# First attention of a two-layer perceiver: the split keys are turned by a transposing transfer, and the work of a batch gets new places

## The edit

The 13 TensorE transposes and the two ScalarE copies of a batch go. SyncE issues instead one transposing transfer `k_turned <- k_split` for the batch after next, as soon as its low halves are made, and at the start of the next batch two plain transfers copy `k_turned` into `k_one` and the whole of `k_both`. Behind it in SyncE's order stand the second half of the maximum queries, which waits for it, and the shift row of the next batch. The maximum search waits for both placements at its first step. The tables of places all change: the rotation on GpSimd stands ahead of additions 2 and 1 (it was 5 and 4), the low halves ahead of 8 and 7 (12 and 7), the last values of a batch behind unit 7 of the next (1). In the preamble some row turns and copies are put in another order.

```diff
-TURN_U = (0, 3)
-VALUES_U = ({10: (0, 1, 2, 3), 13: (4,), 23: (5,), 24: (6, 7, 8), 25: (9, 10, 11)},
-            {9: (0,), 12: (1,), 17: (2, 3), 20: (4, 5), 22: (6,), 24: (7, 8), 25: (9, 10, 11)})
-LAST_VALUES_U = 1
-LAST_VALUES = ((12,), (12,))
-HOLD_U = (5, 7)
-SUMS_U = (7, 14)
-MAX_U = ((6, 9, 11, 15, 17, 19, 21, 24), (5, 8, 10, 13, 15, 19, 21, 23))
-INVERT_STEP = (2, 5)
+VALUES_U = ({9: (0, 1, 2, 3), 18: (4,), 23: (5, 6), 25: (7, 8, 9, 10)},
+            {12: (0, 1, 2), 15: (3,), 17: (4, 5), 19: (6, 7, 8), 25: (9, 10, 11)})
+LAST_VALUES_U = 7
+LAST_VALUES = ((11, 12), (12,))
+HOLD_U = (7, 8)
+SUMS_U = (4, 10)
+MAX_U = ((3, 6, 9, 11, 14, 16, 20, 23), (3, 7, 9, 12, 14, 16, 19, 21))
+INVERT_STEP = (2, 6)
 NORM_STEP = (3, 7)
-PRODUCT_STEP = (6, 8)
-QUERY_STEP = (4, 5)
+PRODUCT_STEP = (6, 3)
+QUERY_STEP = (4, 6)
 OUT_STEP = 7
-ROPE_K, KEY_LOW_K = (5, 4), (12, 7)
-KEY_HIGH_U = (21, 15)
-QUERY_U = (15, 18)
+ROPE_K, KEY_LOW_K = (2, 1), (8, 7)
+KEY_HIGH_U = (16, 6)
+QUERY_U = (13, 16)
...
+        k_turned = sb("k_turned", [P, KT, P], F16)
...
             def place_maximum_queries(n, j):
 
                 sp.wait_ge(query_high, 2 * ((n - j) // 2) + 2 if isinstance(n, int) else n - j + 2)
-                sp.dma_start(q_max[j][:, :, :], q_hi[:, j, :, :]).then_inc(q_max_placed[j], 16)
-
-            def place_key_highs(n, j, piece):
-
-                first, end = P * TURNS[piece][0], min(P * TURNS[piece][1], L)
-                sp.wait_ge(keys_turned, 2 * n + piece + 1)
-                sp.dma_start(k_one[j][0:DC, first:end], k_both[j][DC:P, first:end]).then_inc(k_one_placed[piece], 16)
+                sp.dma_start(q_max[j][:, 0:4, :], q_hi[:, j, 0:4, :]).then_inc(q_max_placed[j], 16)
+                if not (isinstance(n, int) and n < 2):
+                    sp.wait_ge(keys_turned, 16 * (n + 1))
+                sp.dma_start(q_max[j][:, 4:8, :], q_hi[:, j, 4:8, :]).then_inc(q_max_placed[j], 16)
+
+            def turn_keys(n):
+                sp.dma_start(k_turned[:, :, :], k_split[:, :, :, :].rearrange("p t a d -> p (t a d)"), transpose=True).then_inc(keys_turned, 16)
+
+            def place_keys(n, j):
+                turned = k_turned[:, :, :].rearrange("p t k -> p (t k)")
+                if isinstance(n, int) and n < 2:
+                    sp.wait_ge(keys_turned, 16 * (n + 1))
+                else:
+                    sp.wait_ge(score_ready, UNITS * (n - 1))
+                sp.dma_start(k_one[j][0:DC, :], turned[DC:P, 0:L]).then_inc(keys_placed, 16)
+                sp.dma_start(k_both[j][:, :], turned[:, 0:L]).then_inc(keys_placed, 16)
...
             def step(i):
                 for j in range(2):
                     b = 2 * i + j
                     if exists(b + 1):
-                        for piece in range(2):
-                            place_key_highs(b + 1, 1 - j, piece)
+                        if not (isinstance(b, int) and b == 0):
+                            place_keys(b + 1, 1 - j)
+                        sp.wait_ge(score_ready, UNITS * b + 1)
+                        place_queries(b + 1, 1 - j)
+                        if not (isinstance(b, int) and b == 0):
+                            sp.wait_ge(value_done, KT * b)
                         place_kv(b + 1, 1 - j)
-                        place_queries(b + 1, 1 - j)
-                    if exists(b + 4):
-                        load_next(b + 4, j)
...
                     if exists(b + 2):
+                        sp.wait_ge(key_low, b + 3)
+                        if exists(b + 4):
+                            load_keys(sp, b + 4, j)
+                        sp.wait_ge(keys_placed, 32 * (b + 2))
+                        if exists(b + 4):
+                            load_key_rest(sp, b + 4, j)
+                        turn_keys(b + 2)
                         place_maximum_queries(b + 2, j)
                     if exists(b + 1):
                         place_shift(b + 1, 1 - j)
...
-            def turned_copy(n, j, piece):
-                first, end = P * TURNS[piece][0], min(P * TURNS[piece][1], L)
-                act.wait_ge(turned_ready, 2 * n + piece + 1)
-                act.activation(k_both[j][:, first:end], w_bank[:, :].bitcast(F16)[:, 0:end - first], ACT.Copy).then_inc(keys_turned, 1)
...
-            def turn_keys(n, piece):
-
-                first, end = TURNS[piece]
-                if piece == 0:
-                    pe.wait_ge(key_low, n + 1)
-                else:
-                    pe.wait_ge(keys_turned, 2 * n + 1)
-                for t in range(first, end):
-                    last = pe.transpose(w_bank[:, :].bitcast(F16)[:, P * (t - first):P * (t - first) + P],
-                                        k_split[:, t, :, :].rearrange("p a d -> p (a d)"), ident16[:, :])
-                last.then_inc(turned_ready, 1)
...
-                    pe.wait_ge(q_max_placed[j], 8 * n + 8 * j)
-                if s < 2:
-                    pe.wait_ge(k_one_placed[s], 16 * (n + 1))
+                    pe.wait_ge(q_max_placed[j], 16 * n + 16 * j)
+                if s == 0:
+                    pe.wait_ge(keys_placed, 32 * (n + 1))
```

More of the change, by code:

```diff
@@ L27 @@
 KEY_HALVES = ((0, 801), (801, 1601))
-TURNS = ((0, 8), (8, KT))
 RING = 7
@@ L153, in part_one, with load_keys, load_key_rest, load @@
         CONSTS = 6
-        def load(sp, b, j):
+        def load_keys(sp, b, j):
             src = a["ctx"][bass.ds(b, 1), :, :].rearrange("a l d -> (a l) d")
             sp.dma_start(raw[j][:, 0:FULL_T, :], src[0:FULL_T * P, :].rearrange("(p t) d -> p t d", t=FULL_T)).then_inc(keys_in[j], 16)
+        def load_key_rest(sp, b, j):
+            src = a["ctx"][bass.ds(b, 1), :, :].rearrange("a l d -> (a l) d")
             sp.dma_start(raw[j][0:TAIL, FULL_T, :], src[FULL_T * P:L, :]).then_inc(keys_in[j], 16)
+        def load(sp, b, j):
+            load_keys(sp, b, j)
+            load_key_rest(sp, b, j)
         products = sb("products", [P, KT, 2, DC])
@@ L191, in part_one @@
         kc_kr = first.y_t[:, :, :].rearrange("p c (a d) -> p (c a) d", d=DC)
-        y_rest = sb("y_rest", [P, 2, GT, D])
-        y = [first.y[:, :, :], y_rest[:, 0, :, :], y_rest[:, 1, :, :], first.y[:, :, :]]
+        y_rest = sb("y_rest", [P, GT, D])
+        y = [first.y[:, :, :], y_rest[:, :, :], first.y[:, :, :], y_rest[:, :, :]]
         m_bank = [ctx.enter_context(nc.psum_tensor(f"m_bank{k}", [P, 1024], F32)) for k in range(2)]
@@ L205, in part_one @@
         kv_placed = sem("kv_placed")
-        turned_ready = sem("turned_ready")
         keys_turned = sem("keys_turned")
-        k_one_placed = [sem(f"k_one_placed{piece}") for piece in range(2)]
+        keys_placed = sem("keys_placed")
         q_max_placed = [sem(f"q_max_placed{j}") for j in range(2)]
@@ L271, in _, with place_query_highs, place_query_lows, place_queries @@
         def _(sp):
-            def place_queries(n, j):
+            def place_query_highs(n, j, part):
+                e, to = part
+                sp.dma_start(q_both[j][DC * to:DC * to + DC, HH * e:HH * e + HH, :], q_hi[DC * e:DC * e + DC, j, :, :]).then_inc(query_placed, 16)
+            def place_query_lows(n, j):
                 sp.wait_ge(query_low, 2 * ((n - j) // 2) + 2 if isinstance(n, int) else n - j + 2)
                 for e in range(2):
[L276 to L279, removed]
+                    sp.dma_start(q_shift[j][0:DC, HH * e:HH * e + HH, :], q_lo[DC * e:DC * e + DC, j, :, :]).then_inc(query_placed, 16)
+            def place_queries(n, j):
+                for part in ((0, 0), (0, 1), (1, 0), (1, 1)):
+                    place_query_highs(n, j, part)
+                place_query_lows(n, j)
             def place_kv(n, j):
@@ L298, in place_shift @@
                              shift_row[:, :]).then_inc(shift_placed, 16)
-            def load_next(n, j):
-                sp.wait_ge(products_made, n - 1)
-                load(sp, n, j)
             def step(i):
@@ L353, in _ @@
             sp.wait_ge(job_ready, 4)
+            sp.wait_ge(key_low, 1)
+            turn_keys(0)
             place_kv(0, 0)
-            for piece in range(2):
-                place_key_highs(0, 0, piece)
+            place_keys(0, 0)
             for piece in range(2):
                 place_first_queries(piece)
+            sp.wait_ge(key_low, 2)
+            sp.wait_ge(keys_placed, 32)
+            turn_keys(1)
+            place_keys(1, 1)
             place_maximum_queries(1, 1)
             place_queries(0, 0)
-            load_next(2, 0)
-            load_next(3, 1)
+            for n in range(2):
+                sp.wait_ge(products_made, n + 1)
+                load(sp, n + 2, n)
             place_shift(0, 0)
@@ L427, in query_copy @@
                     act.wait_ge(query_placed, QUERY_DMAS * 2 * tile)
-                    act.wait_ge(q_max_placed[1], 16 * tile)
+                    act.wait_ge(q_max_placed[1], 32 * tile)
                     if isinstance(tile, int) and tile == 1:
@@ L431, in query_copy @@
```

(40 more changed lines are left out.)

## What the kernel has to compute

```python
def _L0_xattn_ref(hidden_q, kv_c, Wq, w_kc_q, w_kc_kv, W_qr, W_kr, Wo):   # per batch: 64 x 256, 1601 x 64
    q_hk = (hidden_q @ Wq.T).reshape(b, s, H, K)                  # H = 16, K = 128
    q_big = jnp.einsum('bshk,hkq->bshq', q_hk, w_kc_q)
    kv_rope = kv_c * cos[None] + _rotate_half(kv_c) * sin[None]
    q_r = jnp.einsum('bshq,hqr->bhsr', q_big, W_qr)
    k_r = jnp.einsum('bld,hdr->bhlr', kv_rope, W_kr)
    scores = jnp.einsum('bhsr,bhlr->bhsl', q_r, k_r)
    attn = jax.nn.softmax(scores, axis=-1)
    ctx_c = jnp.einsum('bhsl,bld->bhsd', attn, kv_rope)
    ctx_lat = jnp.einsum('bhsd,hkd->bshk', ctx_c, w_kc_kv)
    return ctx_lat.reshape(b, s, H * K) @ Wo.T
...
x = x + _L0_xattn_ref(_layernorm(x, axis=-1), ctx_512, ...)
x = x + _L0_attn_ref(...); x = x + _L0_ffn_ref(...); x = x + _L1_xattn_ref(...)
x = x + _L1_attn_ref(...); x = x + _L1_ffn_ref(...)
```

## Baseline

| | before |
|---|---|
| time, median of 3 | 1729.53 us |
| profiled execution | 1733.22 us, span 1731.4 us |
| PE busy | 1657.8 us, 96% |
| POOL busy | 1093.4 us, 63% |
| DVE busy | 1093.1 us, 63% |
| ACT busy | 739.0 us, 43% |
| first attention, batch loop | about 76 to 1207 us of the span |
| granted TensorE clock, mean | 0.99 |

### One profiled run, no edit

How to read it: one execution, slowest core, us unless ns; L and a number is a source line. 1 busy time by engine, 2 the same in 40 slices (tenths; PEclk the granted TensorE clock), 3 DMA queues, 4 the chain that set the end, 5 groups by cost and what they waited for, 6 DMA issues and landing times. The chain is left out here.

```text
span 1731.4 us, 25774 instructions
## 1 busy us (share of the span) xinstructions
PE 1657.8 (96%) x8354; PEld 730.8 (42%) x8354; DVE 1093.1 (63%) x1755; ACT 739.0 (43%) x1369; POOL 1093.4 (63%) x484
## 2 busy tenths in 40 slices
PE   7799999999999999999999999999999999999998
PEld 7433332332423323233233332333655554656554
DVE  5457665676566756666567656659555567655676
ACT  2345545454455455454545545544323420324320
POOL 1189999999999999999999999993101200001200
PEclk9799999999999999999999999999999999999999
DMA  8131112111121111111111112100611100021000
GB/s 275 50 119 47 40 36 60 49 36 36 39 66 39 36 39 52 50 39 36 55 53 33 39 36 60 31 24 15 262 46 30 25 1 12 13 54 23 11 1 25
DMA packets 61563, 86.47 MB, mean 50 GB/s; under 512 B 20186, under 2 KB 48290, under 8 KB 60260
## 3 DMA queue, kind: packets, MB, share of 16 engines
q1 hardware_dynamic: 61508, 85.75, 16.7%
HBM read 44.43 MB, written 2.16 MB: 27 GB/s over the span
## 5 line engine op out<-in xcount | busy, mean ns | idle before, releaser
L415 POOL TENSOR_TENSOR shared<-shared 128x1024 f32<-128x1024 f32 x372 | 918.2, 2470 | 100.1 <-ACT shared L483 74.8
L555 DVE TENSOR_REDUCE maxes<-m_bank 128x1 f32<-128x801 f32 (+1 forms) x512 | 482.4, 984 | 383.9 <-PE m_bank L688 383.0
L483 ACT ACTIVATE shared<-s_bank 128x512 f32<-128x512 f32 (+1 forms) x832 | 474.4, 599 | 446.6 <-PE s_bank L709 433.1
L720 PE MATMUL v_bank<-shared,kv_both 128*64 128x512 f32 (+1 forms) x1664 | 407.9, 608 | 0.0
L706 PE MATMUL s_bank<-q_both,k_both 128*128 128x512 f16 (+1 forms) x832 | 324.3, 390 | 17.3 <-ACT shared L483 13.0
L709 PE MATMUL s_bank<-q_shift,k_one 65*128 65x512 f16 (+1 forms) x832 | 318.2, 383 | 1.6 <-DMA q_shift<-shift_row 1.6
L706 PEld LDWEIGHTS s_bank<-q_both,k_both 128*128 128x128 f16 (+1 forms) x832 | 81.1, 97 | 351.1 <-ACT shared L483 209.5
L1173 POOL TENSOR_TENSOR xs<-xs,xmax 128x512 f32<-128x512 f32 x32 | 33.4, 1043 | 257.8 <-DVE xmax L1392 257.8
L720 PEld LDWEIGHTS v_bank<-shared,kv_both 128*64 128x64 f32 (+1 forms) x1664 | 99.8, 136 | 203.8 <-issue 153.4
L688 PE MATMUL m_bank<-k_one,q_max 64*128 64x512 f16 (+2 forms) x512 | 131.4, 337 | 10.2 <-DVE maxes L555 8.9
L688 PE MATMUL m_bank<-k_both,q_max 64*128 64x512 f16 (+2 forms) x512 | 131.4, 337 | 0.0
(11 more groups left out here) (176 smaller groups left out, 1756.3 us busy)
## 6 DMA issues: line engine op xcount, KB each, us to landing
kv_both<-kv_next SPq DMA_DIRECT2D x32, 416.0 KB, 2.9
raw<-in_ctx SPq DMA_DIRECT2D x32, 384.0 KB
q_both<-q_hi SPq DMA_DIRECT2D x128, 64.0 KB, 2.0
wo<-in_wo SPq DMA_DIRECT2D x2, 2048.0 KB, 11.3
k_one<-k_both SPq DMA_DIRECT2D x32, 128.0 KB, 2.2
q_shift<-q_lo SPq DMA_DIRECT2D x64, 64.0 KB, 2.0
wide_k<-in_zeros SPq DMA_DIRECT2D x2, 2048.0 KB, 17.8
q_max<-q_hi SPq DMA_DIRECT2D x31, 128.0 KB, 2.1
```

The source lines that it names most:

```text
L415: pool.tensor_tensor(sums[j][0:rows(k), :, :], before[0:rows(k), :, :], probs[k % RING][0:rows(k), :, :], ALU.add).then_inc(sum_added, 1)
L483: act.activation(probs[k % RING][0:n_rows, half, :], s_bank[u % 2][0:n_rows, :], ACT.Exp).then_inc(exp_done, 1)
L555: dve.tensor_reduce(maxes[:, g, part:part + 1], m_bank[r][:, 0:end - first], AX.X, ALU.max).then_inc(max_taken, 1)
L720: last = pe.matmul(v_bank[DC * half:DC * half + DC, :], kv[j][0:rows(t), t, :], probs[t % RING][0:rows(t), half, :], start=(t == 0), stop= ...
```

## On the chip

New time over old: 0.9904, so faster.

The changed kernel takes 1712.84 us, the median of 4 runs (1710.79 to 1716.5), against 1729.14 us before (4 runs): a ratio of 0.9904, 95% interval 0.9893 to 0.9916, so 16.3 us faster. The prediction had 1696 us and 34 us of gain: the right sign, about half the size.

A forecast was written before the change was run, and what follows sets the result against it. TensorE and GpSimd were taken to fill the batch loop, GpSimd's 32.3 us a batch limiting the gain to 3 us. 1.3 us over 31 batches, 40 us, less 6 us gave about 34 us: 1696 us, range 1674 to 1732 us.

The forecast's parts named there:

- GpSimd can give back up to 3 us a batch, and its 2.6 us wait is the gain: Batch start: GpSimd's 32.3 us stay of 35.3; most of its 2.59 us wait closes, gaining 1.3 us a batch, 40 us.
- TensorE sheds 0.7 us of transposes, which lets it keep ahead: Batch loop: TensorE loses about 0.7 us of transposes a batch and so can keep ahead; no separate gain was priced.
- Both copies on ScalarE go, and the places change: Batch start: copies of 1.02 and 0.66 us and last values at unit 1 go; the rotation moves into GpSimd's gap.
- 6 us for new small waits in places that are all new: Changed places: 6 us taken off the 40 us gain for new small waits, leaving about 34 us.
- The placing transfers at the start of a batch may hold up the first maximum search: Batch start: transfers land in 2.9 us, unit 3 comes some 2 us in; TensorE's wait there reduces the gain.
- If the transposing transfer takes 12 us, the shift row is late: SyncE's order: at 12 us or more, each batch start waits about 4 us, costing 124 us; kernel about 1820 us.

## Looking back

### Why the prediction was only half right in size

**The main cause.** In the steady loop (batches 4 to 27) a batch became 0.38 us shorter, where 1.3 us were forecast: a pair of batches went from 70.57 to 69.80 us. TensorE sets the pace there, together with its round trip through ScalarE: it has two score banks and must wait for an exponential to free one. At the start of a batch it has few other tasks, so work taken off it turns largely into waiting. A pair lost 1.5 us of transposes and 1.2 us of values, maximum steps and changes between kinds of work, but the waits grew by 1.9 us: 0.5 us behind unit 1 of both batches, where the last values had stood before (from 0.31 to 0.80 us behind its score), and 0.8 us at unit 14 of the odd batches, where TensorE now waits for VectorE's maximum; other waits went or came by less. With the 13 transposes alone put back into the changed kernel, without a reader, the time rose by 8.6 us, from 1712.8 to 1721.4 us, though they take 23 us in all. With ScalarE's copies put back as well it rose by 24.5 us more, to 1745.9 us, with not one TensorE instruction added.

**GpSimd can give back up to 3 us a batch, and its 2.6 us wait is the gain.** This is the step that failed. The prediction read GpSimd's 2.59 us wait at the start of one batch, took it to stand in every batch, and priced half of it, 1.3 us a batch, 40 us in all. But that wait stood only in the odd batches. GpSimd's whole idle time was 4.0 us a pair of batches, 2.0 us a batch and not 3; the waits at the starts shrank by 1.0 us a pair, 0.5 us a batch. The second half of the error is that GpSimd doesn't set the pace of the changed kernel. It is busy for 1036.7 of the 1124.6 us of the batches, 92%, but with every addition an eighth shorter, 51 of 52 units of a pair of batches kept their length within 0.02 us. That kernel took 1702.0 us, 10.9 us less than the changed one, and 9.6 us of this came through one unit, where VectorE's products ran 3.02 instead of 3.77 us because GpSimd's addition ended sooner after they started. GpSimd isn't far off, though: with the products of odd batches moved behind the last maximum, TensorE waited 0.3 us a pair for GpSimd's last addition, and the kernel took 1710.0 us where 0.8 us a pair had been freed. Whether GpSimd held the loop anywhere before the change was not tried.

**TensorE sheds 0.7 us of transposes, which lets it keep ahead.** The size is right: 0.73 us a batch by starts. The word "ahead" hid the point, which is what TensorE waits for without them. With the turning left out of the old places (but for one transpose of each piece) the kernel gained 9.1 us: 0.4 us behind unit 0, and nothing behind unit 3, where a single transpose took the same 0.57 us to the next score as five had, because the score waits for an exponential anyway.

**Both copies on ScalarE go, and the places change.** The copies matter more than the prediction made of them, and the new places give the steady loop nothing by themselves. With the turning left out, a pair of batches takes 69.72 us in the old places and 69.80 us in the new ones. The changed kernel is still 8 us faster than the old places without the turning (1712.8 against 1720.8 us), but 6.5 us of this lie in batches 28 to 30, and about 3 us of them are a lower granted clock in batch 30 of the latter (0.91). With the transposes and both copies put into the new places the kernel took 1745.9 us, 16 us more than before the change: the new places have no values behind unit 1 to cover a longer round trip, so they are a loss unless ScalarE is free there.

**6 us for new small waits in places that are all new.** Under-priced. The new place of VectorE's products in odd batches alone makes TensorE stand about 0.8 us at unit 14, 12 us over the loop; of this about 0.5 us a pair can be had by moving them, as the run showed.

**The placing transfers at the start of a batch may hold up the first maximum search.** They didn't: unit 3 with its maximum step takes 0.98 us, as such units do everywhere. SyncE issues both before the batch's first score (673.58 and 674.14 us for a batch that starts at 675.98), and they land in 3.0 and 3.3 us. It is close in the even batches, though: there the second is issued 1.0 us before the first score and lands 2.4 us after it, 0.1 us before the maximum step starts.

**If the transposing transfer takes 12 us, the shift row is late.** It takes 4.6 us from issue to landing, median of 32, and SyncE's issue 2.1 us. The shift row leaves in time; the profile has one wait for it, 1.6 us in batch 0, as before the change. The Trainium skill, "Advanced Engine Details and Errata", section "X-Bar Transpose (TRN2)", says that transposing DMAs are as fast as regular ones. The trace agrees only in part: the plain transfer `kv_both <- kv_next`, 416 KB as well, takes 2.7 us. SyncE is held 2.1 us by the one and 0.5 us by the other, so most of the difference is in the issue.

**The edges.** Of the 15.8 us only 9.2 lie in the steady loop, so the total of 16.3 us is partly luck: at 0.38 us a batch the loop would have given 12 us. Batch 0 became 3.3 us shorter and batch 30 2.6 us, and the preamble 0.9 us longer. Batch 0 and the preamble say little, since they differ by as much between runs that are the same up to there: 37.6 to 41.1 us and 74.7 to 77.2 us in six kernels with the new preamble. Which piece of the change shortened the last batches was not tried.

### What to carry to other kernels

Before pricing work that is taken off the engine that sets the pace, look at the step from its start to the next start of the critical chain, and ask what the next instruction would wait for without it: work that stands in a wait is nearly free, and taking it out pays only if something else moves in. A gap on an engine that is 92% busy is no proof that this engine sets the pace; in a loop that repeats exactly, a table of steps by place, of two kernels side by side, shows which place moved and by whom. And before a wait in one batch is multiplied by the number of batches, look at the next batch too: in a loop written two batches to a turn the wait stood in every other one. Places and work have to be judged together: here the removal alone gave 9 us of gain, and the new places with the old work 16 us of loss.

### What the runs showed of the hardware

- Two score banks and one exponential of 0.6 us make a round trip: bare units come in pairs of about 1.5 us (1.02 and 0.49 us), though TensorE's own work for two is 0.9 us and ScalarE's 1.1 us. Cutting the exponential by 0.1 us shortened the pair by 0.14 us (0.92 and 0.45).
- VectorE's products, with two inputs in SBUF, take 1.88 us with no GpSimd addition beside them. Started during an addition they end 1.75 us after that addition ends, with additions of either length: 3.77 us when they start 0.34 us into an addition of 2.36 us, 3.02 us when they start 0.80 us into one of 2.08 us. The GpSimd addition issued meanwhile stands in its turn and takes 3.87 us. The Trainium skill, "SBUF — State Buffer", section "Who interferes with whom", describes the pair of ports that both engines share as an exclusive lock that is held for a whole instruction; these durations agree.
- A step from the second score matmul to values, sums, a maximum step or the shift row takes 0.31 us, to another score, a transpose, a query or a projection 0.22 us. The new places have 25 steps of the first kind in a pair of batches where the old had 30, which is 0.5 us.
- Moving a transfer's bytes from 86 to 113 MB and its packets from 61,563 to 122,346 cost TensorE nothing that shows: where TensorE doesn't wait, units with the same work behind them take the same time in both kernels within 0.02 us (a maximum step 0.98 us, one tile of values 1.55 us).
- After two waits of 1.0 us each the granted clock of TensorE was 0.91 over batch 30 of one kernel, and its 512-column score matmuls took 0.63 us instead of 0.38 us; the same two waits in batch 30 of the kernel before left it at 1.00. The dip cost about 3 us.
